# Pairwise products of gathered embeddings with a small tower: each of the first ten couples gathered when the one ahead has landed

## The chip, the cores and the metric

The kernel runs on one core of a Trainium2 chip. The metric is the device time of one execution in microseconds (us); lower is better. Everything is in fp32.

## The reference

```
e = jnp.stack([tbl_0[ids[:, 0]], ..., tbl_39[ids[:, 39]]], axis=1)   # 512 x 40 x 64
p = e[:, rowidx]                          # the 780 pairs i < j of 40 rows
q = e[:, colidx]
z = jnp.einsum('bie,fie,bif->bi', p, param, q)                       # 512 x 780
h = jnp.concatenate([z, dense_ctx], axis=1)                          # 512 x 796
h = jnp.maximum(h @ W_top1 + b_top1, 0.0)                            # 512 x 512
h = jnp.maximum(h @ W_top2 + b_top2, 0.0)                            # 512 x 256
y = h @ W_top3                                                       # 512 x 1
```

Every sample takes one row of 64 numbers out of each of 40 tables. Each pair of rows gets a number through a 64 x 64 matrix of its own (`param`, 780 of them), and the numbers go through a three-layer tower.

## The kernel before

The 512 samples are handled in two halves (s = 0, 1) of 256, and the 40 features in 20 couples (n = 0..19) of two features each, 2n and 2n+1. For a half and a couple four gathers are issued by POOL (`gather(s, f)`, twice, line 431): two features times two tiles of 128 samples. Each gather is an indirect DMA of 128 rows of 256 bytes, 32 KB, into `emb`. All four increment one semaphore, `gathered[s][n]`, by 16 on landing; a whole couple has landed when it is at 64 (`16 * 2 * PER`, PER = 2).

PE turns a couple (`turn_x`, line 468) into `xT` by two transposes through the bank `abank`, which ACT empties (line 680, 682). `turn_x` waits for the couple's semaphore. Couples 0 to 11 of the first half are turned one by one, all later ones two at a time (four transposes, "xx").

PE then works through 200 units. A unit is a product of turned features with matrices from `param` into one of three PSUM tiles `upsum`, followed by a multiplication on DVE into `prod` (line 658, 659, 665, semaphore `multiplied`). The stretch of units for a couple n pairs it with all features ahead of it, so it grows with n: 1 unit for couple 1, 5 for couple 9, 10 for couple 19 of the first half. Sums over the 64 elements are made in four ways: PE by a selector (T and C units, line 546, into `zbank`), ACT (S units, line 703), DVE (V units, line 639), or POOL halves a product first (H units, line 448, semaphore `halved`) and DVE sums the rest five units later.

What sets the order around the change:

- POOL's program is in order. After two small set-up operations it waits for the ids, then issues the 40 gathers of couples 0 to 9 of the first half without a wait. After them come, by unit number u, the gathers of the later couples (two for each half of five units, each behind a wait that `multiplied` has reached u) and the halvings of H units (behind a wait for their product). The gates of couples 10 to 13 are u = 6 to 23; the first halvings belong to units 14, 17, 22 and 24.
- PE's program is in order too. The turn of couple n stands ahead of its stretch, up to four units ahead for couples 8 to 11, and six or more for later ones. The turn of couples 12 and 13 stands after unit 29, the last of couple 10's stretch.
- SP issues the loads of `param` (`load`, line 397): three at the start, and the load for couple n+3 when PE has finished the stretch of couple n. They go from 96 KB (couple 1) to 1,248 KB (couple 19). After the seventh of them the small weights, W_top2 (512 KB) and the first W_top1 (1,792 KB, line 409) follow without a wait.
- The same 16 DMA engines carry the gathers and the loads.

The names that matter below: `GATHER_FIRST` = 10, the number of couples whose gathers stand ahead of the loop over units; `gather`, `turn_x`, `load`.

Of the kernel before, what the change touches and what calls it, by code (L numbers as in the profile page):

```python
# [31 lines left out]
TURN_BACK = 6  # L32
TURNS_BACK = [0, 0, 0, 0, 0, 0, 0, 0, 2, 2, 4, 4]
PAIRED_FROM = 12

GATHER_FIRST, GATHER_FROM, GATHER_STEP = 10, 6, 5

# [108 lines left out]
def pairwise_tower_kernel(nc, dense_ctx, ids, tables, param, W_top1, b_top1, W_top2, b_top2, W_top3, out):  # L146
# [4 lines left out]
    PER = BB // HALVES  # L151
# [74 lines left out]
    for q in range(1, NQ):  # L226
        s, n = stretches[q]["s"], stretches[q]["n"]
        at = stretches[q]["first"]
        if s == 1 or n >= PAIRED_FROM:
            if n % 2 == 0:  # L230
# [75 lines left out]
    with ExitStack() as ctx:  # L306
# [6 lines left out]
        def sem(name):  # L313
            return ctx.enter_context(nc.semaphore(name))
# [30 lines left out]
        gathered = [[sem(f"gathered{s}_{n}") for n in range(NC)] for s in range(HALVES)]  # L345
# [26 lines left out]
        def slot(u):  # L372
            return prod[:, u % SLOTS, :]
# [47 lines left out]
        @block.gpsimd  # L421
        def _(pool):
            pool.memset(ident[:], 0.0).then_inc(ident_zero, 1)
            pool.wait_ge(ident_zero, 1)
            pool.affine_select(out=ident[:], in_=ident[:], compare_op=ALU.not_equal, fill=1.0, base=0,
                               pattern=[[-1, P]], channel_multiplier=1).then_inc(ident_ready, 1)
            pool.wait_ge(ids_in, 16)

            def gather(s, f):
                for c in range(s * PER, (s + 1) * PER):  # L430
                    pool.indirect_dma_start(  # L431
                        emb[:, c, f, :], None, tables[f],
                        bass.IndirectOffsetOnAxis(ap=rows_id[:, c, f:f + 1].bitcast(U32), axis=0),
                    ).then_inc(gathered[s][f // 2], 16)

            for n in range(GATHER_FIRST):
                gather(0, 2 * n)
                gather(0, 2 * n + 1)
            for u in range(NU):
                for s, f in gather_at.get(u, []):  # L440

                    pool.wait_ge(multiplied, u)
                    gather(s, f)
                if units[u]["by"] == "H":

                    pool.wait_ge(multiplied, u + 1)
                    p = slot(u).rearrange("p (q h f) -> p q h f", h=2, f=E // 2)
                    pool.tensor_tensor(p[:, :, 0, :], p[:, :, 0, :], p[:, :, 1, :], ALU.add).then_inc(halved, 1)  # L448
# [340 lines left out]
```

## Time and profile before

| | us |
|---|---|
| median of 3 runs | 346.36 (344.58 to 348.38) |
| profiled execution | 347.48 |
| its span, first to last instruction | 345.7 |

| engine | busy us | share of the span |
|---|---|---|
| PE (matmul) | 304.5 | 88% |
| DVE | 260.8 | 75% |
| ACT | 231.3 | 67% |
| POOL | 217.4 | 63% |

The profile shows one execution. PE is the TensorE matmul, PEld its weight load, DVE VectorE, ACT ScalarE, POOL GpSimd, SP the engine that issues the large loads. "Busy" counts the instructions' own time: for a gather that is POOL's time to issue it, and not the transfer. Shares are averages over stages with different limits; the stretches and the chain of work that ended last tell them apart. Matmuls are pipelined, so their ends are modelled. "issue" is time in which an engine waited for nothing that the profile shows. Releasers are inferred from semaphore events.

### The profile page before, as it was taken

Reading aid. Unit: us, or ns where it says so; the run is one execution under the profiler, and the core shown is the slowest. Engines: PE = TensorE matmul, PEld = TensorE weight load, DVE = VectorE, ACT = ScalarE, POOL = GpSimd, SP = SyncE. Lnnn points to the kernel's source line nnn. Section 1 sums busy time; section 2 is a strip of 40 time slices with the busy share of each in tenths; the row PEclk is TensorE's granted clock in tenths of the full one; section 3 lists DMA queues with packets and bytes.
Section 4 is the critical chain, followed back from the end, with each engine's and each line's share of the span. In section 5 each row is a group of like instructions: output and inputs, shape, how many; then the busy total and the mean of one; then the engine's idle time right before and its main releaser. Section 6 shows DMA issues by size and latency. Waiting matters only on the chain.

```text
span 345.7 us, 7011 instructions
## 1 busy us (share of the span) xinstructions
PE 304.5 (88%) x2192; PEld 156.7 (45%) x2192; DVE 260.8 (75%) x278; ACT 231.3 (67%) x1783; POOL 217.4 (63%) x217
## 2 busy tenths in 40 slices
PE   0348837987999999999999999989999999999997
PEld 0123413443544444445654646554544534456665
DVE  0024773994999999999888697867789999986450
ACT  1000854675799779989835998893889988990003
POOL 5777777888688888888876867864686322220000
PEclk9999996998999999999999999999999999999999
DMA  3133584452444433411145453318433234000000
GB/s 78 27 77 94 147 288 147 150 144 94 126 139 141 154 95 95 156 33 35 25 121 139 133 159 99 123 47 322 143 126 123 58 123 149 2 1 3 0 2 0
DMA packets 12935, 35.57 MB, mean 103 GB/s; under 512 B 4705, under 2 KB 5985, under 8 KB 11618
## 3 DMA queue, kind: packets, MB, share of 16 engines
q1 hardware_dynamic: 7778, 29.88, 25.8%
q0 software_dynamic: 5120, 5.25, 7.5%
q8 instruction: 17, 0.28, 0.3%
q14 instruction: 20, 0.16, 0.1%
HBM read 35.12 MB, written 0.00 MB: 102 GB/s over the span
## 4 chain that ended last, share of the span: by engine, by line
PE 56%; issue 15%; DVE 14%; POOL 10%; ACT 3%; DMA 3%; DVEq 0%
PE upsum L596 18%; DVE prod L665 12%; PE upsum L591 11%; POOL emb L431 10%; PE zbank L546 9%; PE upsum L490 4%; PE abank L490 4%; PE abank L468 2%; ACT prod L703 2%; DMA emb<-tbl,rows_id 2%; PE upsum L558 2%; DVE z L639 2%; PE upsum L562 1%; PE abank L526 1%; PE upsum L615 1%
## 5 line engine op out<-in xcount | busy, mean ns | idle before, releaser
L703 ACT ACTIVATE prod<-prod 128x64 f32<-128x64 f32 x864 | 206.5, 243 | 7.2 <-DVE prod L665 6.5
L431 POOL DMA_INDIRECT emb<-tbl,rows_id x160 | 151.7, 948 | 52.0 <-issue 37.9
L703 ACT ACTIVATION_READ_ACCUMULATOR prod<-prod 128x1 f32 x864 | 163.7, 189 | 0.0
L665 DVE TENSOR_TENSOR prod<-upsum,emb 128x1024 f32<-128x1024 f32 x108 | 128.0, 1215 | 24.8 <-PE upsum L596 24.6
L596 PE MATMUL upsum<-w,xT 64*128 64x512 f32 x432 | 114.6, 630 | 3.6 <-DVE prod L665 2.6
L665 DVE TENSOR_TENSOR prod<-upsum,xT 128x1024 f32<-128x1024 f32 x72 | 85.7, 1215 | 24.2 <-PE upsum L591 24.1
L448 POOL TENSOR_TENSOR prod<-prod 128x512 f32<-128x512 f32 x51 | 65.0, 1277 | 38.8 <-DVE prod L665 38.2
L591 PE MATMUL upsum<-xT,w 64*128 64x256 f32 x576 | 78.4, 399 | 2.0 <-DVE prod L665 1.3
L591 PEld LDWEIGHTS upsum<-xT,w 64*128 64x128 f32 x576 | 54.8, 191 | 28.7 <-issue 13.6
L596 PEld LDWEIGHTS upsum<-w,xT 64*128 64x128 f32 x432 | 37.8, 189 | 48.0 <-issue 24.1
L546 PE MATMUL zbank<-prod,sel 128*32 128x256 f32 x696 | 50.8, 386 | 0.0
L468 PE MATMUL abank<-ident,emb 128*128 128x128 f32 x80 | 15.8, 311 | 29.4 <-DMA emb<-tbl,rows_id 25.5
L639 DVE TENSOR_REDUCE z<-prod 128x16 f32<-128x512 f32 (+1 forms) x54 | 38.0, 703 | 0.0
L546 PEld LDWEIGHTS zbank<-prod,sel 128*32 128x32 f32 x696 | 18.2, 109 | 36.3 <-issue 19.0
L658 DVE TENSOR_TENSOR prod<-upsum,xT 128x512 f32<-128x512 f32 x20 | 13.7, 683 | 25.1 <-PE upsum L563 25.1
L680 ACT ACTIVATE xT<-abank 128x256 f32<-128x256 f32 x12 | 4.6, 382 | 40.9 <-PE abank L468 40.9
L468 PEld LDWEIGHTS abank<-ident,emb 128*128 128x128 f32 x80 | 8.8, 150 | 43.1 <-issue 21.6
L695 ACT ACTIVATE zT<-zbank 128x256 f32<-128x256 f32 x6 | 2.3, 381 | 24.4 <-PE zbank L546 24.4
L682 ACT ACTIVATE xT<-abank 128x512 f32<-128x512 f32 x14 | 8.3, 593 | 13.1 <-PE abank L468 13.1
L558 PE MATMUL upsum<-xT,w 64*64 64x256 f32 x40 | 13.8, 427 | 2.1 <-ACT xT L680 1.9
L490 PE MATMUL abank<-zT,w 128*128 128x256 f32 (+1 forms) x56 | 13.9, 393 | 1.3 <-ACT xT L682 1.3
L490 PE MATMUL upsum<-zT,w 128*128 128x256 f32 (+1 forms) x56 | 13.9, 390 | 0.5 <-ACT zT L695 0.5
(42 smaller groups left out, 156.9 us busy)
## 6 DMA issues: line engine op xcount, KB each, us to landing
w<-W_top SPq DMA_DIRECT2D x2, 1792.0 KB, 9.4
emb<-tbl,rows_id POOLq DMA_INDIRECT x160, 2.5
w<-param SPq DMA_DIRECT2D x2, 1248.0 KB, 6.9
w<-param SPq DMA_DIRECT2D x2, 1152.0 KB, 5.0
w<-param SPq DMA_DIRECT2D x2, 1120.0 KB
w<-param SPq DMA_DIRECT2D x2, 1024.0 KB, 4.9
w<-param SPq DMA_DIRECT2D x2, 992.0 KB, 4.8
w<-param SPq DMA_DIRECT2D x2, 896.0 KB
```

Source lines behind the costliest of these rows:

```text
L431: pool.indirect_dma_start(emb[:, c, f, :], None, tables[f], bass.IndirectOffsetOnAxis(ap=rows_id[:, c, f:f + 1].bitcast(U32), axis=0),).th ...
L448: pool.tensor_tensor(p[:, :, 0, :], p[:, :, 0, :], p[:, :, 1, :], ALU.add).then_inc(halved, 1)
L468: last = pe.transpose(abank[:, x * PB + c * P:x * PB + (c + 1) * P], emb[:, s * PER + c, 2 * (n + x):2 * (n + x) + 2, :].rearrange("p i e ...
L490: return pe.matmul(to, w1[0:rows_of(s, g), g, m * P:(m + 1) * P], zT[0:rows_of(s, g), room(s, g), :], start=start, stop=stop)
L546: last = pe.matmul(zbank[t * QUAD:(t + 1) * QUAD, 0:PB], sel[:, QUAD - 2 - 2 * d["r"]:2 * QUAD - 2 - 2 * d["r"]], slot(u)[:, t * PB:(t + 1 ...
L558: pe.matmul(t[0:E, 0, 0:PB], ws[hi, 0:E], xT[hi, s, n - 1, :], start=True, stop=True)
L591: last = pe.matmul(tile(u)[:, h, x * PB:(x + 1) * PB], w[rows, x_load % W_SLOTS, base + x * P:base + (x + 1) * P], xT[rows, s, n, :], star ...
L596: last = pe.matmul(tile(u)[:, h, :], xT[rows, s, n, at:at + P], w[rows, x_load % W_SLOTS, base:base + BANK], start=True, stop=True)
L639: dve.tensor_reduce(z_view(u), v, AX_X, ALU.add).then_inc(reduced_v, 1)
L658: dve.tensor_tensor(to[:, 0:2 * PB], t[:, 0, :], xT[:, s, n - 1:n + 1, :].rearrange("p m b -> p (m b)"), ALU.mult)
L665: dve.tensor_tensor(to.rearrange("p (h q) -> p h q", h=2), t[:], f.broadcast_to([P, 2, BANK]), ALU.mult).then_inc(multiplied, 1)
L703: last = act.activation(ring[:, x * E:(x + 1) * E], ring[:, x * E:(x + 1) * E], ACT.Copy, accum_out=z_view(u)[:, x:x + 1])
```

## The change

POOL's loop over the first ten couples gets a wait ahead of every couple but the first: the four gathers of couple n are issued when all four of couple n-1 have landed. The gathers themselves, their order and everything on the other engines stay.

```diff
             for n in range(GATHER_FIRST):
+                if n > 0:
+
+                    pool.wait_ge(gathered[0][n - 1], 16 * 2 * PER)
                 gather(0, 2 * n)
                 gather(0, 2 * n + 1)
             for u in range(NU):
```

On POOL, from its first gather to its first halving, the program before holds these rows (a row is a line, an operation, its tiles and shape; "x39" is that many in a row, and in brackets are the semaphores waited for):

```order
L431 DMA emb<-tbl,rows_id 128x64 [waits ids_in]
L431 DMA emb<-tbl,rows_id 128x64 x39
L431 DMA emb<-tbl,rows_id 128x64 [waits multiplied]
L431 DMA emb<-tbl,rows_id 128x64
L431 DMA emb<-tbl,rows_id 128x64 [waits multiplied]
L431 DMA emb<-tbl,rows_id 128x64
```

In the changed program the same place on POOL begins like this; `gathered0_0` is the semaphore of couple 0 of the first half, and so on:

```order
L432 DMA emb<-tbl,rows_id 128x64 [waits ids_in]
L432 DMA emb<-tbl,rows_id 128x64 x3
L432 DMA emb<-tbl,rows_id 128x64 [waits gathered0_0]
L432 DMA emb<-tbl,rows_id 128x64 x3
L432 DMA emb<-tbl,rows_id 128x64 [waits gathered0_1]
L432 DMA emb<-tbl,rows_id 128x64 x3
L432 DMA emb<-tbl,rows_id 128x64 [waits gathered0_2]
L432 DMA emb<-tbl,rows_id 128x64 x3
```

The pattern goes on to `gathered0_8`, nine waits; then the gathers of couple 10 follow with their waits for `multiplied`, as before. No row moved, the row of 39 is cut into nine groups of four and the first three.

On PE nothing changes. The place at which it turns couples 12 and 13, in the program before, is this; the waits are those of the transposes:

```order
L546 MATMUL zbank<-prod,sel 32x256 [waits multiplied]
L546 MATMUL zbank<-prod,sel 32x256 x3
L468 MATMUL abank<-ident,emb 128x128 [waits abank_free,gathered0_13,gathered0_12]
L468 MATMUL abank<-ident,emb 128x128 x3
L558 MATMUL upsum<-xT,w 64x256 [waits multiplied,w_in1,abank_free]
```

The four transposes wait for two gathered couples and for the bank to be empty, and nothing in these rows moved.

## Rows read from the trace of the kernel before

**Rows 1.** The page: busy time by engine, and shares of the chain.

```profile
span 345.7 us, 7011 instructions
PE 304.5 (88%) x2192; PEld 156.7 (45%) x2192; DVE 260.8 (75%) x278; ACT 231.3 (67%) x1783; POOL 217.4 (63%) x217
PE 56%; issue 15%; DVE 14%; POOL 10%; ACT 3%; DMA 3%; DVEq 0%
```

**Rows 2.** Stretches: length, each engine's busy us, PEclk, DMA share, GB/s.

```profile
9.00:34.00 25.00, 14.48 (x72) 6.38 (x72) 5.85 (x8) 1.92 (x5) 18.90 (x21) 1.00 0.28 67
47.50:54.20 6.70, 0.11 (x2) 0.00 (x0) 1.95 (x3) 1.73 (x15) 5.18 (x6) 0.72 0.96 376
54.20:76.50 22.30, 22.22 (x164) 11.07 (x164) 18.39 (x19) 16.79 (x132) 18.10 (x19) 0.93 0.44 124
76.50:80.20 3.70, 0.00 (x0) 0.00 (x0) 2.43 (x3) 0.00 (x0) 3.17 (x3) 1.00 0.76 249
80.20:160.00 79.80, 77.18 (x566) 36.89 (x566) 74.88 (x79) 70.21 (x562) 65.94 (x64) 0.98 0.34 105
160.00:300.00 140.00, 136.90 (x988) 70.73 (x988) 121.33 (x131) 113.73 (x887) 87.20 (x84) 1.00 0.37 118
```

**Rows 3.** Timeline from the start: start, us, instruction, idle before it and releaser.

```profile
3.19 1.10 POOL L431 DMA_INDIRECT emb<-tbl,rows_id  x1 [1.72 <-DMA rows_id<-ids]
...
7.09 0.94 POOL L431 DMA_INDIRECT emb<-tbl,rows_id  x1 [0.30 <-issue]
8.34 0.94 POOL L431 DMA_INDIRECT emb<-tbl,rows_id  x1 [0.30 <-issue]
...
9.64 0.66 PE L468 MATMUL abank<-ident,emb 128*128 128x128 f32 x2 [9.64 <-DMA emb<-tbl,rows_id]
...
12.08 0.94 POOL L431 DMA_INDIRECT emb<-tbl,rows_id  x1 [0.30 <-issue]
```

**Rows 4.** Waits: who waited for whom, us, times, longest.

```profile
POOL prod L448 <- DVE prod L665: 38.2, 19, 5.6
PE abank L468 <- DMA emb<-tbl,rows_id: 25.5, 7, 9.6
POOL emb L431 <- DVE prod L665: 9.6, 13, 3.6
```

**Rows 5.** The chain that ended last, in order of time.

```profile
0.74 2.17 DMA rows_id<-ids
...
47.06 7.13 DMA emb<-tbl,rows_id
54.19 0.04 issue
54.23 0.69 PE abank L468 x2
...
76.46 3.80 issue
80.25 0.63 PE abank L468 x4
```

**Rows 6.** Timeline of POOL, couples 7 to 15 and the first halving.

```profile
42.06 0.95 POOL L431 DMA_INDIRECT emb<-tbl,rows_id  x1 [0.30 <-issue]
...
53.30 0.94 POOL L431 DMA_INDIRECT emb<-tbl,rows_id  x1 [0.30 <-issue]
...
63.01 1.27 POOL L448 TENSOR_TENSOR prod<-prod 128x512 f32<-128x512 f32 x1
...
75.55 0.94 POOL L431 DMA_INDIRECT emb<-tbl,rows_id  x1 [0.31 <-issue]
...
89.72 0.95 POOL L431 DMA_INDIRECT emb<-tbl,rows_id  x1 [0.30 <-issue]
```

**Rows 7.** Timeline of PE: turns of couples 1, 6, 7, 14/15.

```profile
14.48 0.69 PE L468 MATMUL abank<-ident,emb 128*128 128x128 f32 x2 [4.18 <-DMA emb<-tbl,rows_id]
39.49 0.44 PE L468 MATMUL abank<-ident,emb 128*128 128x128 f32 x2
44.56 0.44 PE L468 MATMUL abank<-ident,emb 128*128 128x128 f32 x2 [0.74 <-DMA emb<-tbl,rows_id]
98.06 0.66 PE L468 MATMUL abank<-ident,emb 128*128 128x128 f32 x4
```

**Rows 8.** Timeline of SP's loads; below, two sizes with us to landing.

```profile
17.66 0.33 SPq L397 DMA_DIRECT2D w<-param  x1
33.86 0.33 SPq L397 DMA_DIRECT2D w<-param  x1
39.50 0.33 SPq L397 DMA_DIRECT2D w<-param  x1
43.29 0.33 SPq L397 DMA_DIRECT2D w<-param  x1
45.56 0.52 SPq L409 DMA_DIRECT2D w<-W_top  x1
w<-W_top SPq DMA_DIRECT2D x2, 1792.0 KB, 9.4
w<-param SPq DMA_DIRECT2D x2, 480.0 KB, 3.5
```

**Rows 9.** Single gathers (at 17.07, 33.32, 39.56, 89.72): landing, us.

```profile
DMA to landing us min/median/max: 3.5/3.5/3.5
DMA to landing us min/median/max: 4.0/4.0/4.0
DMA to landing us min/median/max: 3.6/3.6/3.6
DMA to landing us min/median/max: 4.2/4.2/4.2
```

**Rows 10.** Stretches (columns as in rows 2), and two groups of PE.

```profile
52.00:54.00 2.00, 0.00 (x0) 0.00 (x0) 0.00 (x0) 0.00 (x0) 1.65 (x2) 0.50 0.86 346
58.00:60.00 2.00, 2.00 (x22) 0.94 (x22) 1.41 (x2) 1.16 (x10) 1.40 (x2) 1.00 0.57 88
46.48 1.13 PE L596 MATMUL upsum<-w,xT 64*128 64x512 f32 x4
54.85 2.08 PE L596 MATMUL upsum<-w,xT 64*128 64x512 f32 x4
```

**Rows 11.** All gathers, to landing where the trace has it.

```profile
DMA to landing us min/median/max: 2.3/2.5/6.2
```

## The prediction

> **What bounds the kernel now.** I read the page's busy shares first. PE is busy 88% of the span, which makes it look like the bound of the whole [rows 1]. But the chain that ended last gives 10% to POOL's gathers and 3% to DMA [rows 1], and the question is where these lie. The stretches say it: from 9 to 34 us PE is busy 14.48 of 25 us, from 47.5 to 54.2 it is all but idle, from 76.5 to 80.2 it does nothing; from 80.2 on it is busy 77.18 of 79.8 us and then 136.90 of 140 [rows 2]. So there are two regimes, and the border is near 80 us.
>
> In the first regime POOL sets the pace. Its forty free gathers start 1.25 us apart, each 0.94 us long with 0.30 us between them, and nothing else ends the gap [rows 3]. Four make a couple, so a couple costs 5.0 us. The couple has landed 2.4 us after its last gather starts, and PE turns it at once: the last gather of couple 0 starts at 7.09 and PE starts at 9.64; couple 1, 12.08 and 14.48 [rows 3]. The last landing I call T(n) for couple n: T(0) is about 9.57. PE's waits for gathers, 25.5 us in 7, lie here [rows 4].
>
> The chain leaves POOL at the gather that starts at 47.06 (the last of couple 8) and landed only 7.13 us later; from there PE works to 76.46, then stands 3.80 us labelled "issue", then transposes [rows 5]. That label hides a wait. The transposes at 80.25 are those of couples 12 and 13 (four in a row), whose last gather, the 56th of all, starts at 75.55 [rows 6]. PE is waiting for its landing, 4.67 us after the start. POOL has no free time between these points: from 53.30 (first gather of couple 10) to 75.55 it does 15 gathers of 1.25 us and three halvings of 1.27 us that add some 1.16 us each (one gap falls away), 22.2 us, and the distance is 22.25 [rows 6]. So from 3.19 to 75.55 every delay of POOL is a delay of the turn at 80.25. Behind it the next turns have room: couple 15's last gather starts at 89.72, landed 4.2 us later and is turned at 98.06 [rows 6, 7, 9].
>
> **The change, part by part.** No instruction is added but nine waits on POOL, ahead of the first gather of couples 1 to 9. Each wants the four gathers of the couple in front.
>
> *One wait.* Today the next gather starts 1.25 us after the last one of the couple. Now it starts after that one's landing (2.43 us) and POOL's release. The release is bounded by two rows: 0.28 us from the landing of the ids (0.74 + 2.17 = 2.91) to the first gather at 3.19, and 0.04 us for PE (54.19 to 54.23) [rows 3, 5]. I take the first, POOL's own. So a wait costs 2.43 + 0.28 - 1.25 = 1.46 us, and a couple takes 3.75 + 2.43 + 0.28 = 6.46 us for 5.0. Queued behind the wait on POOL are all later gathers and the halvings, and PE, DVE, ACT and SP's loads hang on those. Nine waits give 13.1 us. Nothing hides them, since POOL is the chain there.
>
> *Landings beside loads.* The 2.43 us hold only for a gather that flies alone. Those that start up to 0.6 us ahead of a load of param, or just behind one, land later: 3.5 us for the gather at 17.07 (load issued 17.66), 4.0 for that at 33.32 (load 33.86, itself 3.5 us to landing), 3.6 for that at 39.56 (load 39.50) [rows 8, 9]. Today such a landing delays nobody but PE; with the waits it delays POOL too, and stays. Loads are issued when PE has finished a stretch, 3.2 us behind the turn of couple 1 (17.66 - 14.48), 3.8 behind that of couple 6 (43.29 - 39.49) [rows 7, 8], and the last gather of the next couple would now start 4.0 us behind T(n): much closer to the load. By the distances between load and gather in today's rows the extra landing is between 0 and about 4.2 us in total up to couple 6 (0.4, 0.7, 0, 1.5, 1.6). Only half of the loads fall clearly on a last gather, so I take 2.2. Between them I read the other distances from the same two views. T(6) is then 9.57 + 6 x 6.46 + 2.2 = 50.5, today 39.49 [rows 7].
>
> *The weights of the tower.* The 1,792 KB load of W_top follows 6.07 us behind T(6) (45.56 against 39.49), is 9.4 us to landing, and the gathers issued in it land at its end, 8.63 us after its issue (54.19) [rows 5, 7, 8]. The load hangs on PE's progress, so it moves along: couple 8 lands at 50.5 + 6.07 + 8.63 = 65.2. Two undisturbed couples would take 12.9 of these 14.7 us, so part of the waiting cost is hidden in the transfer here.
>
> *From couple 9 to the turn of 12 and 13.* The last wait passes at 65.2; gather 41 starts at 65.2 + 0.28 + 5.0 = 70.5, now 53.30. POOL's 22.25 us of work follow without a gap if DVE is ahead of it; relative to couple 8's landing POOL is then 6.2 us later than now, so the units' progress that gathers and halvings wait for is there earlier. The 56th gather starts at 92.7. Its landing is 2.4 us alone or 4.67 beside the 864 KB load, as now; the load follows PE's last unit of couple 10's stretch, which DVE can only let through when the first halvings are in, about when this gather starts. I take 3.6. The turn is at 96.3 instead of 80.2: **16.1 us later**.
>
> *Behind the turn.* PE's 265 us after 80.25 are work on a bound that the change doesn't touch, and all of it is released relative to this turn. POOL stands at most 2.2 us later relative to it than now, against 4.1 us between couple 15's landing (89.72 + 4.2) and its turn [rows 6, 7, 9]. So nothing is added and nothing regained. The DMA rows lose nothing either: same bytes.
>
> Sum: the profiled execution took 347.48 us (span 345.7 and 1.8 around it) and would take 363.6. That execution is 1.1 us above the median, 346.36, so I forecast 346.36 + 16.1 = 362.5.
>
> The Trainium skill's page "DMA: Bandwidth & Descriptors", section "Anatomy of one DMA", gives a DMA from GpSimd about 2.0 us of fixed cost, most of it the receipt of the last write, with issue cheap beside it. An estimate by that page for 32 KB is 2.1 us, a wait then costs 1.1 us and nine of them 10 us: it too speaks against waiting between small DMAs. The trace has the duration, 2.4 us, so that is used.
>
> **The rivals.**
> *A: landings stay at 2.4 us.* If a gather spaced out by waits passes beside the loads, W_top's too, the shift is 13.1 us less the 2.2 us that the landing at 80.22 took too long: 10.9, or 357.3 us. For it: the gather at 42.06, 1.2 us ahead of a load (43.29), was followed by its turn at 44.56, 2.5 us on [rows 6, 7, 8]. Against it: 3.5, 4.0, 7.13. Chance 0.18. The same page's section "Queues, rings and completion order" says that each DMA engine goes round-robin between queues packet by packet, by which a small gather would not wait for the whole of a load; the 7.13 us disagree with the strong form of it.
> *B: POOL is not what the 3.80 us wait for.* Then only couple 8's landing counts: 61.3 to 65.2 for 54.19, 7 to 11 us, about 355.5 us. The label "issue" speaks for it; against it, the transposes' only other wait is a bank that ACT emptied long before. Chance 0.07.
> *C: PE's clock.* In the stall at couple 8 the granted clock fell to 0.50, which is 1.2 GHz, and was back at 1.00 only from 58 us on; four L596 took 2.08 us at 54.85 and 1.13 at 46.48 [rows 10]. More and longer waits ahead of couple 9 could keep PE at 1.2 GHz through couples 8 to 11, and its 22.3 us of work there [rows 2] would grow past POOL's 27.5 + 2.4; from 8 us of growth on it decides, and gives 20 to 24 us, 368 us. Chance 0.09.
> *D, the other side: not slower.* The mechanism would be slack: the waits disappear where POOL would have waited anyway. It waits 9.6 us for DVE ahead of gathers and 38.2 ahead of halvings [rows 4], but hardly any before 80 us. It decides if a landing comes within 0.97 us of the gather's start (1.25 - 0.28); the fastest seen took 2.3 [rows 11]. Or the landings of 7.13 and 4.67 us fall to 2.4 at no price, which gives 347.5 - 6.9 = 340.6. Together 0.04, about 346.
>
> **How the numbers follow.** My forecast has 0.62. Its own bounds are loads never or always in the way: T(6) 2.2 us down or 2 up, and the last landing 1.2 down or 1.1 up, so 359.1 to 365.6. To leave out no more than two tenths the range takes in A below and part of C above: 357.0 to 367.5. About 1% is what a measurement here can tell from no change. All cases but D lie over it: slower 0.95, same 0.03, faster 0.02.
>
> **What would show it.** Right: groups of four gathers with a gap ahead of the fifth of about 1.5 us more than 0.30, nine times; couple 8's turn at 63 to 67; couples 12 and 13 turned at 93 to 99; PE's stretch from there to the end as long as now (265 us, to 1 us). Landing of fourth gathers above 3 us in some couples. Wrong: no wait of PE ahead of the four transposes (B), L596 at 0.5 us a matmul and more between couples 9 and 12 (C), or PE idle for gathers behind couple 14, which would mean that POOL's lateness is carried on.

## The result, and the profile after

| | before | after |
|---|---|---|
| median of 4 runs, us | 345.48 | 363.73 |
| runs, us | 344.58 to 348.38 | 362.88 to 365.77 |
| profiled execution, us | 347.48 | 364.46 |
| its span, us | 345.7 | 362.7 |

The change makes the kernel slower: ratio 1.049, 95% interval 1.0436 to 1.0544 (the quotient of the two medians in the table is 1.053). The two profiled executions are 17.0 us apart, and that is the number that the traces have to explain. The medians are 18.2 us apart. Part of the difference between these two numbers is that the kernel before itself takes 343.6 to 344.6 us in some executions and 346 to 349 in others; the experiments point to a cause.

The page of the changed kernel. All engines do the same work as in [rows 1], PE with 6.7 us more of busy time (311.2 for 304.5), and DMA's share of the chain went from 3% to 9%:

```profile
span 362.7 us, 7011 instructions
PE 311.2 (86%) x2192; PEld 158.5 (44%) x2192; DVE 261.2 (72%) x278; ACT 231.2 (64%) x1783; POOL 217.3 (60%) x217
PE 50%; issue 14%; DVE 14%; DMA 9%; POOL 9%; ACT 3%; DVEq 0%
```

The timeline of POOL in the changed kernel (start, us, instruction, idle before it and its releaser) at the first gathers of couples 1, 2, 4, 9 and 10, and at the 56th gather. It answers [rows 3] and [rows 6]:

```profile
6.97 0.94 POOL L432 DMA_INDIRECT emb<-tbl,rows_id  x1 [0.30 <-issue]
9.63 0.94 POOL L432 DMA_INDIRECT emb<-tbl,rows_id  x1 [1.71 <-DMA emb<-tbl,rows_id]
...
16.05 0.94 POOL L432 DMA_INDIRECT emb<-tbl,rows_id  x1 [1.72 <-DMA emb<-tbl,rows_id]
...
29.65 0.94 POOL L432 DMA_INDIRECT emb<-tbl,rows_id  x1 [2.38 <-DMA emb<-tbl,rows_id]
...
65.52 0.94 POOL L432 DMA_INDIRECT emb<-tbl,rows_id  x1 [5.76 <-DMA emb<-tbl,rows_id]
...
70.51 0.94 POOL L432 DMA_INDIRECT emb<-tbl,rows_id  x1 [0.30 <-issue]
...
92.73 0.94 POOL L432 DMA_INDIRECT emb<-tbl,rows_id  x1 [0.30 <-issue]
```

A gather that follows its neighbour still starts 0.30 us after the end of it. The nine that wait stand idle for 1.65 to 5.76 us instead. The waits of POOL say it in one row, which has no counterpart before:

```profile
POOL emb L432 <- DMA emb<-tbl,rows_id: 20.1, 9, 5.8
```

20.1 us of waiting replace nine gaps of 0.30 us, which were there anyway; 17.4 us are new. Of these, 17.2 us are lateness against the kernel before, since POOL's first gather started 0.1 us earlier in this execution (3.08 us, before 3.19). The lateness builds up like this, in starts of a couple's first gather (and of the 56th gather, the last of couple 13):

| first gather of couple | before, us | after, us | later by |
|---|---|---|---|
| 1 | 8.34 | 9.63 | 1.3 |
| 4 | 23.32 | 29.65 | 6.3 |
| 8 | 43.31 | 55.07 | 11.8 |
| 9 | 48.31 | 65.52 | 17.2 |
| 10 | 53.30 | 70.51 | 17.2 |
| 56th gather | 75.55 | 92.73 | 17.2 |

The stretches of the changed kernel, cut at the same events as [rows 2] (length; PE, PEld, DVE, ACT, POOL busy us; granted clock, DMA share, GB/s). The border of the two regimes moved from 80.2 to 97.2 us, and behind it the rows are those of before: 77.20 of 79.8 us and 136.90 of 140 for PE.

```profile
57.50:65.30 7.80, 0.41 (x2) 0.00 (x0) 1.71 (x3) 2.02 (x18) 1.89 (x2) 0.71 0.81 316
65.30:93.50 28.20, 25.54 (x164) 12.00 (x164) 18.43 (x19) 16.78 (x132) 22.56 (x23) 0.84 0.35 101
93.50:97.20 3.70, 0.03 (x4) 0.00 (x0) 2.50 (x3) 0.00 (x0) 3.21 (x4) 1.00 0.81 257
97.20:177.00 79.80, 77.20 (x566) 36.78 (x566) 74.98 (x79) 70.19 (x562) 66.08 (x65) 0.98 0.34 105
177.00:317.00 140.00, 136.90 (x988) 70.72 (x988) 121.37 (x131) 113.72 (x887) 87.15 (x84) 1.00 0.38 118
```

The chain that ended last now goes through the landing of couple after couple, where [rows 5] had one. These are the last gathers of couples 1, 4, 7 and 8, and PE's stall ahead of couples 12 and 13:

```profile
13.38 2.41 DMA emb<-tbl,rows_id
...
33.40 2.33 DMA emb<-tbl,rows_id
...
52.48 2.34 DMA emb<-tbl,rows_id
58.81 6.45 DMA emb<-tbl,rows_id
...
93.53 3.71 issue
```

And the turn of couples 12 and 13 on PE is at 97.23 (80.25 before), 17.0 us later, with the same stall of 3.7 us ahead of it:

```profile
97.23 0.63 PE L472 MATMUL abank<-ident,emb 128*128 128x128 f32 x4 [3.71 <-issue]
```

From there to the end of the span it is 265.5 us, and before it was 265.5 us too. So all of the difference is made ahead of this turn, and the experiments test whether it is POOL's lateness.

### The profile page after: what moved, and what is told of

It reads as the page before. It is cut to its first block, busy times and chain, and to the rows that moved or that the text cites. A ratio compares the mean times of both kernels' runs of the same rounds, so it can differ in the third digit from the quotient of the medians.

```text
span 362.7 us, 7011 instructions
## 1 busy us (share of the span) xinstructions
PE 311.2 (86%) x2192; PEld 158.5 (44%) x2192; DVE 261.2 (72%) x278; ACT 231.2 (64%) x1783; POOL 217.3 (60%) x217
## 4 chain that ended last, share of the span: by engine, by line
PE 50%; issue 14%; DVE 14%; DMA 9%; POOL 9%; ACT 3%; DVEq 0%
PE upsum L600 16%; DVE prod L669 12%; PE upsum L595 11%; DMA emb<-tbl,rows_id 9%; POOL emb L432 8%; PE zbank L550 8%; PE upsum L494 4%; PE abank L494 4%; ACT prod L707 2%; PE abank L472 2%; DVE z L643 2%; PE upsum L562 2%; PE upsum L566 1%; PE abank L530 1%; PE upsum L619 1%
## 5 line engine op out<-in xcount | busy, mean ns | idle before, releaser
L600 PE MATMUL upsum<-w,xT 64*128 64x512 f32 x432 | 117.4, 642 | 5.7 <-DVE prod L669 2.6
L595 PE MATMUL upsum<-xT,w 64*128 64x256 f32 x576 | 80.8, 408 | 2.0 <-DVE prod L669 1.3
L595 PEld LDWEIGHTS upsum<-xT,w 64*128 64x128 f32 x576 | 56.2, 196 | 29.9 <-issue 14.7
L600 PEld LDWEIGHTS upsum<-w,xT 64*128 64x128 f32 x432 | 37.9, 190 | 50.9 <-issue 24.1
L550 PE MATMUL zbank<-prod,sel 128*32 128x256 f32 x696 | 52.5, 396 | 0.0
```

The costliest lines, as they stand in the source:

```text
L550: last = pe.matmul(zbank[t * QUAD:(t + 1) * QUAD, 0:PB], sel[:, QUAD - 2 - 2 * d["r"]:2 * QUAD - 2 - 2 * d["r"]], slot(u)[:, t * PB:(t + 1 ...
L595: last = pe.matmul(tile(u)[:, h, x * PB:(x + 1) * PB], w[rows, x_load % W_SLOTS, base + x * P:base + (x + 1) * P], xT[rows, s, n, :], star ...
L600: last = pe.matmul(tile(u)[:, h, :], xT[rows, s, n, at:at + P], w[rows, x_load % W_SLOTS, base:base + BANK], start=True, stop=True)
```

## The experiments

The theory is that POOL's gathers are the chain up to the turn of couples 12 and 13, and that a wait on POOL costs what the landing and POOL's release take beyond the issue time that covers them. The rivals are that PE's own work sets that turn (B of the prediction), that every wait costs the same wherever it stands, and that spacing or the waiting instruction itself costs. Each ratio is against the kernel before on the same chip, whose median stands beside it. The first four edits are edits of the changed kernel.

### Waits, but for the couple two ahead

```diff
-                if n > 0:
+                if n > 1:
-                    pool.wait_ge(gathered[0][n - 1], 16 * 2 * PER)
+                    pool.wait_ge(gathered[0][n - 2], 16 * 2 * PER)
```

> Each of couples 2 to 9 waits for the couple two ahead (eight gathers in a row at most): eight waits instead of nine, each met by a gather that started 6.25 us earlier. Theory (a wait costs the landing less the issue time that covers it): at a landing of 2.4 us every wait is already met, so POOL's starts stay at 1.25 us, the turn of couples 12 and 13 stays at 80.2 us and the time at that of the kernel before, within 1 us. Even beside a load, where a gather took up to 4.2 us to land, the cover is enough. Rival (the waiting instruction itself costs, or spacing the gathers out does): part of the 17 us shows here too, from 2 us up.

346.52 us median against 346.96, ratio 0.9984 (0.9928 to 1.004). POOL's 56th gather starts at 75.53 (75.55 before), the turn is at 80.28. Eight waits that are met cost nothing, so the price is not in the instruction. Nothing is spaced out here either, so this run says nothing of spacing by itself.

### The same nine waits, two gathers later

```diff
                 gather(0, 2 * n)
                 if n > 0:
                     pool.wait_ge(gathered[0][n - 1], 16 * 2 * PER)
                 gather(0, 2 * n + 1)
```

(The wait stood ahead of both gathers.)

> The same nine waits, each moved behind the first two gathers of its couple (six gathers in a row at most). Theory: two gathers cover 2.5 us more, so a wait costs only what the landing of the couple in front takes beyond about 3.5 us. That is nothing for couples 0 to 7 and 3.4 us for couple 8, which lands 7.1 us after its last gather because W_top1 is in flight: the turn of couples 12 and 13 is 3 to 4 us later, 349 to 350 us. Rival (each wait costs whatever stands ahead of it): above 355 us.

350.94 us median against 346.96, ratio 1.0127 (1.0025 to 1.0229). Of the nine waits the trace has a single one left, that for couple 8:

```profile
POOL emb L432 <- DMA emb<-tbl,rows_id: 3.7, 1, 3.7
```

Couple 9's first gather starts at 48.27 (48.31 before), couple 10's at 56.69 (53.30), and the 56th at 78.89, 3.3 us later. The turn came at 82.82, 2.6 us later, since its landing was 0.8 us shorter. The eight other waits are covered by the 2.5 us of issue that now stand in front of them. The profiled executions are 3.6 us apart (351.11 and 347.48). The other 1.0 us lies behind the turn: over the six us that follow it PE was granted a clock of 0.53, where the kernel before had 0.72, and the next turn is 18.8 us away and not 17.8. The expected 349 to 350 us left this out.

### Only the wait ahead of couple 9

```diff
-                if n > 0:
+                if n == 9:
```

> Only the wait ahead of couple 9 stays. Theory: this one wait costs 7.13 + 0.26 - 1.25 = 6.1 us on POOL, since couple 8 lands behind W_top1; couple 9's first gather starts at 54.4 instead of 48.3. The turn of couples 12 and 13 is then 4 to 6 us later (the landing of the last gather, 4.67 before, may fall to 2.4): 350 to 352 us. Rival (the nine waits cost the same each, 17 / 9 = 1.9 us): 347.5 us. Rival B of the prediction (PE's own work sets the turn of 12 and 13): couple 8 lands as before, so nothing is lost and the time is that of before.

352.53 us median against 346.96, ratio 1.0186 (1.0083 to 1.0288). POOL's timeline, couple 9's first gather and the 56th:

```profile
53.62 0.94 POOL L432 DMA_INDIRECT emb<-tbl,rows_id  x1 [5.78 <-DMA emb<-tbl,rows_id]
...
80.82 0.94 POOL L432 DMA_INDIRECT emb<-tbl,rows_id  x1 [0.30 <-issue]
```

Both are 5.3 us later than before. The turn was at 84.57, 4.3 us later, as the last landing took 3.7 us and not 4.67. One wait of nine costs POOL 5.3 of 17.2 us, so the waits do not cost the same each.

### Only the waits ahead of couples 1 to 4

```diff
-                if n > 0:
+                if 0 < n < 5:
```

> Only the waits ahead of couples 1 to 4 stay. Theory: couple 4's first gather starts at 29.7 as in the changed kernel (23.3 before), 6.3 us later, POOL keeps this lateness without adding to it, and the turn of couples 12 and 13 comes 6 us later: 351 to 352.5 us. With the run that keeps only the wait ahead of couple 9, and the four waits between at some 1.4 us each, that makes the 17 us. Rival (early lateness is caught up before the turn of couples 12 and 13, since couple 8 waits for W_top1 anyway): under 349 us.

353.2 us median against 346.96, ratio 1.0186 (1.0066 to 1.0306); four waits cost about as much as the one ahead of couple 9. POOL's timeline, first gathers of couples 4 and 8 and the 56th gather:

```profile
29.95 0.94 POOL L432 DMA_INDIRECT emb<-tbl,rows_id  x1 [2.43 <-DMA emb<-tbl,rows_id]
...
49.91 0.94 POOL L432 DMA_INDIRECT emb<-tbl,rows_id  x1 [0.30 <-issue]
...
82.11 0.94 POOL L432 DMA_INDIRECT emb<-tbl,rows_id  x1 [0.30 <-issue]
```

They are 6.6 us late at couple 4, at couple 8 and at the 56th gather alike. Lateness on POOL is neither caught up nor does it grow. With 5.3 us for the wait ahead of couple 9 and 5.4 for the four ahead of couples 5 to 8 (from the starts in the table above, 55.07 - 43.31 less 29.65 - 23.32), it makes 17.3 us; the changed kernel has 17.2. No run holds these four alone. The end is less exact than POOL: here the last landing took 3.5 us and the turn came at 85.69, 5.4 us late.

### The tower's weights later, without and with the waits

```diff
-                if x == W_SLOTS + 6:
+                if x == W_SLOTS + 12:
```

W_top1, W_top2, W_top3 and the biases are now loaded at 96.7 to 98.6 us in the first kernel and at 110.9 to 112.8 in the second (the expectation has 115). In the first kernel this is the only edit, in the second it stands beside the nine waits.

> The kernel before, with the tower's weights (W_top1, W_top2, W_top3 and the biases) loaded six loads of param later, near 115 us instead of 45 us; they are needed only near 190 us. Couple 8 should land about 2.5 us after its last gather (49.6) instead of 7.1 (54.2). Theory (POOL's gathers are the chain up to the turn of couples 12 and 13): POOL did not wait for that landing, its 56th gather stays at 75.5, so the turn stays between 78 and 80.3 and the time gains 0 to 2 us although PE's stall of 6.6 us is gone. Rival B of the prediction (PE's work from couple 8 on sets that turn): the gain is 4 to 5 us.

> The changed kernel (all nine waits) with the same later load of the tower's weights. Theory: here POOL does wait for couple 8, so its landing (6.4 us after the last gather in the changed kernel) counts in full. It falls to 2.5 us, couple 9's first gather starts at about 61.5 instead of 65.5, and the time falls by 4 us, to 359 to 360 us: one edit that is worth 4 us with the waits and 0 to 2 without. Rival: the same gain in both.

Without the waits: 347.01 us against 346.88, ratio 1.0047 (1.0009 to 1.0085), no gain. PE's turns of couple 8 and of couples 12 and 13 in it:

```profile
49.50 0.44 PE L468 MATMUL abank<-ident,emb 128*128 128x128 f32 x2 [1.03 <-DMA emb<-tbl,rows_id]
...
79.67 1.09 PE L468 MATMUL abank<-ident,emb 128*128 128x128 f32 x4 [3.72 <-issue]
```

Couple 8 is turned 4.7 us earlier, PE's stall of 6.6 us is down to 1.0, and the turn of 12 and 13 moves by 0.6 us only. The time went into waiting for POOL at another place: POOL reaches its first halving at 62.99 us, behind its gathers (63.01 before), DVE stands 4.34 us for it, and PE 2.35 us for DVE. Rival B, by which 4 to 5 us should have been gained, falls.

With the waits, couple 8's last gather landed in 2.40 us and not 6.45, and couple 9 starts at 61.83 and not 65.52:

```profile
61.83 0.94 POOL L432 DMA_INDIRECT emb<-tbl,rows_id  x1 [1.72 <-DMA emb<-tbl,rows_id]
```

The turn of 12 and 13 is at 93.61, 3.6 us earlier, and the profiled executions are 3.6 us apart (360.83 and 364.46). The median is 361.4 us against 346.88, ratio 1.0483 (1.0408 to 1.0559). From 363.73 that is 2.3 us, less than the 4 expected; the changed kernel was not run again beside this one. The waits turned a transfer that had been beside the chain into a part of it.

### The turn of couples 12 and 13 three units later

```diff
-                place(min(at, stretches[q + 1]["first"] - 1) - TURN_BACK - (2 if s == 1 and n < 6 else 0), ("xx", s, n), down=True)
+                place(min(at, stretches[q + 1]["first"] - 1) - (3 if s == 0 and n == 12 else TURN_BACK) - (2 if s == 1 and n < 6 else 0), ("xx", s, n), down=True)
```

> The kernel before, with the turn of couples 12 and 13 three units later in PE's order (three units ahead of its stretch instead of six). Theory: the 3.6 to 3.8 us that PE stands ahead of this turn are the landing of the 56th gather, so PE does units 30 to 32 in that time and the stall all but goes; the gain is 2 to 3.8 us as far as POOL, which stands later relative to PE, does not hold up the halved sums or couples 14 and 15 (4.1 us of room). Rival (the stall is something that the profile calls issue, a bank or a load of param): it moves along with the turn, no gain.

On the kernel before: 343.71 us against 346.88, ratio 0.9948 (0.991 to 0.9986), all twelve runs within 343.56 to 343.81. The turn is at 80.62 with nothing ahead of it:

```profile
80.62 0.66 PE L468 MATMUL abank<-ident,emb 128*128 128x128 f32 x4
```

So the event that PE waited for did not move along with the turn, as a wait for the bank would have done. That it is the landing of the 56th gather, the runs with a later load for couple 13 show below.

> Both edits on the kernel before: tower weights later, and the turn of couples 12 and 13 three units later. Theory: with PE no longer bound to POOL at unit 30, an earlier couple 8 can be used, up to what POOL and DVE allow; 3 to 5 us under the kernel before in all. Rival (POOL's pace holds at couples 14 and 15 instead): no more than the late turn alone.

With the later weights on top: 343.67 us against 346.88, ratio 0.9956 (0.9918 to 0.9995), the same. The earlier couple 8 still buys nothing, so the expectation that it could be used fails. The trace shows what takes it, which is POOL's pace again. POOL issues gather after gather without a gap and then makes its first halving, DVE waits for it to sum the rest, and PE waits for DVE:

```profile
62.91 1.28 POOL L448 TENSOR_TENSOR prod<-prod 128x512 f32<-128x512 f32 x1
64.22 0.69 DVE L639 TENSOR_REDUCE z<-prod 128x16 f32<-128x512 f32 x1 [3.58 <-POOL prod L448]
65.89 2.90 PE L596 MATMUL upsum<-w,xT 64*128 64x512 f32 x8 [1.98 <-DVE prod L659]
```

In the late-turn kernel without the later weights this halving starts at 62.95, and neither DVE nor PE waits there.

### The load of param for couple 13 one unit later

```diff
-                    sp.wait_ge(u_ready, stretches[loads[x - W_SLOTS]]["end"])
+                    sp.wait_ge(u_ready, stretches[loads[x - W_SLOTS]]["end"] + (1 if x == W_SLOTS + 9 else 0))
```

(The load now follows unit 30 and not 29. Unit 30 is behind the turn, so the load moves behind it, from 75.50 to 79.74 us. The expectation speaks of two units and of 82 us.)

> The kernel before, with the load of param for couple 13 (864 KB) issued two units later: behind PE's unit 31 (near 82 us) and not behind unit 29 (75.5 us, 0.05 us from the start of the 56th gather). Theory: the 56th gather then flies alone, lands at 78.0 and not at 80.2, PE stands 1.5 us and not 3.8 ahead of the turn of couples 12 and 13 and keeps its clock: the turn at 78 and the time at 343.5 to 345 us, near the lowest runs of the kernel before, whose runs go from 343.6 to 348.8. If the tie of this load with this gather is also what makes those runs differ, the runs of this kernel lie within 1 us. Rival (the landing is slow for another reason): turn at 80.2, spread as before.

> The changed kernel with the same later load for couple 13. In it the 56th gather starts at 92.73, 0.17 us behind that load (92.56), and landed in 4.4 us. Theory: it lands in 2.4 us, the turn of couples 12 and 13 is at 95.2 and not 97.2, and the time 2 to 4 us lower, 360 to 362 us. Rival: no change, 363.7.

On the kernel before: 343.72 us against 346.88, ratio 0.9934 (0.9901 to 0.9968), all twelve runs within 343.59 to 344.25. PE's timeline has the turn at 78.06 and behind it eight L596:

```profile
78.06 0.63 PE L468 MATMUL abank<-ident,emb 128*128 128x128 f32 x4 [1.60 <-issue]
79.63 1.99 PE L596 MATMUL upsum<-w,xT 64*128 64x512 f32 x8
```

The stretch of six us behind the turn (columns as above, the granted clock is 1.00):

```profile
78.00:84.00 6.00, 5.93 (x48) 3.33 (x50) 4.58 (x7) 5.27 (x39) 4.98 (x5) 1.00 0.54 172
```

In the kernel before, the same eight L596 take half as long again:

```profile
82.41 3.04 PE L596 MATMUL upsum<-w,xT 64*128 64x512 f32 x8
```

and the six us behind the turn have a granted clock of 0.72:

```profile
80.20:86.20 6.00, 5.95 (x34) 2.56 (x34) 2.62 (x4) 4.52 (x34) 4.96 (x5) 0.72 0.12 25
```

The gather landed in 2.5 us and not 4.67. That gives 2.2 us directly, and PE, which stood 1.60 us and not 3.80, kept its clock at 1.00 where it had been 0.72; the distance from this turn to the next fell from 17.8 to 16.2 us (98.06 - 80.25, 94.23 - 78.06). Together 3.8 us. That the second part is the clock, and not the moved load, is borne out by the next run: there the same load is moved on the changed kernel, PE stood 2.62 us, its clock over the six us behind was 0.72 as before, and the distance stayed at 17.75 us.

It also bears on the spread of the kernel before: its runs lie near 343.7 or at 346 to 349, and where the load and the gather no longer fall together (here) or PE no longer waits for the landing (the late turn), all lie near 343.7. The profiled execution of before, 347.48, has both events within 0.05 us. None of its short executions was profiled, so it is inferred that in them the gather landed early enough.

On the changed kernel: 361.88 us against 346.88, ratio 1.0468 (1.0398 to 1.0538), where the changed kernel had 363.73. The gather starts at 91.46 and the turn is at 94.05; it landed in 2.5 us (4.4 in the changed kernel). Of the 3.2 us that the turn is earlier, 1.9 come from this landing and 1.3 were there on POOL before. In this run couple 7's last gather started 0.2 us behind a 608 KB load of param and took 3.9 us to landing, and couple 8's started 5.8 us into W_top1 and took 3.1; in the changed kernel they took 2.3 and 6.4.

### Fewer halvings ahead of the 56th gather

```diff
-SHARES = [(0, 0.55, 0.35, 0.1, 0.0), (14, 0.42, 0.33, 0.0, 0.25)]
+SHARES = [(0, 0.55, 0.35, 0.1, 0.0), (24, 0.42, 0.33, 0.0, 0.25)]
```

On top of the later weights and the later turn.

> The kernel before with the tower weights later, the turn of couples 12 and 13 three units later, and no halvings on POOL below unit 24 (DVE sums these units whole, or PE by the selector): three halvings of 1.27 us less ahead of the 56th gather. Theory (POOL sets the pace up to 80 us): the 56th gather starts 2.5 to 3.5 us earlier, at 72 to 73 us, and part of it reaches the end: 341 to 343 us, if DVE, busy 9.3 of 10 us there, bears the longer sums. Rival (DVE is the next bound): 343.7 us as with the two edits alone, or more.

340.85 us against 346.88, ratio 0.9854 (0.9806 to 0.9901), the runs within 340.81 to 341.02. This lies below every run of both kernels. The 56th gather starts at 72.00, 3.5 us earlier, and the next bound took less of it than feared: against the two edits alone (343.67) 2.8 us reach the end.

> The fastest kernel so far (tower weights later, late turn of couples 12 and 13, no halvings below unit 24) with the load of param for couple 13 issued behind PE's unit 33 instead of unit 29. In that kernel this load (72.14 us) again ties with the 56th gather (72.00), which landed in 5.6 us, and PE stands 1.14 us ahead of the turn. Theory: the gather lands at 74.5, the 1.14 us go, and the time falls from 340.8 to 339.7 us. Rival (the next bound, DVE at 10 of 10 us from 80 us on, takes the gain): 340.8 us.

The load of couple 13 moved behind unit 33 in that kernel (the `+ 1` above as `+ 4`) gave 341.06 us against 348.37, ratio 0.9817 (0.9763 to 0.9871), on another chip; set against the 340.85 it is no gain. The gather landed in 3.7 us, less than 5.6 but not the 2.4 expected, though no load was issued between 65.46 and 78.45 us; what made it late is open. The turn is 1.0 us earlier, with no stall, and at the next turn all of it is gone:

```profile
76.69 0.65 PE L468 MATMUL abank<-ident,emb 128*128 128x128 f32 x4
90.78 0.66 PE L468 MATMUL abank<-ident,emb 128*128 128x128 f32 x4
```

(77.73 and 90.90 without this edit.) PE no longer stands for POOL at this turn, and the work behind it decides. Which engine that is was not separated.

## Why the prediction was right, step by step

The time was forecast as 362.5 us and came out as 363.73; from profile to profile the sum gave 16.1 us and the traces have 17.0. The medians are 18.2 us apart, and the sum is 2.1 us short of that; with before's own spread of 344.58 to 348.38 the profiles are the better test.

- **POOL is the chain up to 80 us.** Right. POOL's 17.2 us at the 56th gather arrive as 17.0 at the turn and 17.0 at the end, and lateness put in by four waits or by one stays on POOL unchanged.
- **The label "issue" is a landing.** Right. The later turn made the stall vanish, and the later load for couple 13 shortened it from 3.80 to 1.60 us, with the landing. Rival B fell with them and with the later weights.
- **One wait costs 1.46 us.** Right. Undisturbed ones cost 1.41 us (1.71 of idle for 0.30), and POOL is released 0.26 us behind the landing (13.38 + 2.41 = 15.79, start 16.05), taken as 0.28.
- **Landings beside loads, 2.2 us up to couple 6.** Too high. The last gathers of couples 1 to 6 landed in 2.4, 2.5, 3.1, 2.3, 2.4 and 2.4 us, 0.5 us in all above six times 2.43. Couple 6 was turned at 48.52 and not at 50.5. The distances between turn and load were taken from the kernel before, and two of them grew by what PE's slower matmuls took: 6.0 us for couple 4 where they had been 4.3, 5.3 for couple 6 where they had been 3.8. Behind the turn of couple 6 the granted clock was 0.70 over 5.3 us (1.00 before), and eight L595 took 1.92 us where the same eight (L591 then) had taken 1.03; behind that of couple 4 four L600 took 2.08 us and not 1.13. So most last gathers were through before the load came.

```profile
48.50:53.80 5.30, 4.81 (x21) 2.33 (x24) 3.23 (x4) 4.19 (x33) 3.77 (x4) 0.70 0.35 107
51.89 1.92 PE L595 MATMUL upsum<-xT,w 64*128 64x256 f32 x8
42.22 1.03 PE L591 MATMUL upsum<-xT,w 64*128 64x256 f32 x8
```

(The last line is of the kernel before.)

- **W_top1 follows 6.07 us behind couple 6's turn, couple 8 lands 8.63 us after it.** Both a little short: the load was issued at 56.12, 7.6 us behind, and the landing came 9.1 us after it. The 1.5 us that the load came later are the 1.5 us by which couple 6's distance grew, the same slip with the other sign, and the two cancel: couple 8 landed at 65.26, 65.2 had been worked out. That this term met its number is luck, its form was right: one wait of 5.76 us.
- **From couple 9 to the turn.** Right: couple 10's first gather at 70.51 (70.5 worked out), the 56th at 92.73 (92.7). Its landing was taken as 3.6 us, between two bounds, and took 4.4; with 0.1 us elsewhere this is the 0.9 us that the sum was short. The load for couple 13 was issued at 92.56, a tie as in the kernel before.
- **Nothing behind the turn.** Right, to 0.1 us. It is not assured: in two of the variants (the waits for the couple two ahead, and the nine waits two gathers later) about 1 us was lost there to the clock.
- **Rival C, the clock.** It set in but did not decide: 65.3 to 93.5 us has a granted clock of 0.84 (0.93 before) and PE busy 25.5 us (22.2) for the same 164 matmuls. That is 3.3 us of the 6.7 us by which PE's busy time grew. PE still stood 3.71 us ahead of the turn. What the clock did change is the distances between turn and load above.
- **Rival A, landings of 2.4 us beside loads.** It fell at W_top1: couple 8's last gather took 6.45 us, and 2.40 when the load was moved away, with the turn 3.6 us earlier. Beside the loads of param it was nearer the truth than the 2.2 us of the sum.
- **D, slack on POOL.** It fell with the nine gaps: none is shorter than 1.65 us.
- **What was not foreseen:** DVE waited 3.6 us for POOL's first halving, once, in a stretch at whose end PE still stood for the gathers, as it did in the kernel with only the later weights (4.34 us).

## What to carry to other kernels

Before a wait is put on an engine that issues transfers, the question is what covers the landing: here the 1.25 us of one gather left 1.4 us open at every wait, those of three left nothing unless a large load was in flight, and one wait behind such a load cost more than three others (5.5 us against 1.4 each). On a chain every such wait is paid in full, and transfers that had run beside the chain are put into it. A stall called "issue" ahead of an instruction with a DMA's semaphore is worth an experiment that moves the instruction.

## What the runs showed of the hardware

In five kernels the 56th gather, 32 KB, started within 0.2 us of the 864 KB load of param, and it took 4.4 to 5.6 us to land (4.7 before, 4.4 in the changed kernel, 5.6 with fewer halvings). With the load moved away it took 2.5 us in two kernels and 3.7 in a third, so the load is not the only thing that delays it. A last gather issued 1.5 to 2.7 us into the 1,792 KB load took 6.4 to 7.1 us, one issued 5.8 us into it 3.1: both kinds landed 8 to 9 us behind the issue of the load.

The later load alone took 3.7 us off the kernel before, from profile to profile. The part of it that is not the landing, 1.6 us, was not in the prediction: PE kept its clock at 1.00 over the six us behind a stall of 1.6 us, and was granted 0.72 behind stalls of 1.98, 2.62 and 3.80 us (a mean between its two levels, 1.2 and 2.4 GHz) and 0.56 and 0.53 behind stalls of 3.59 and 3.94 us. At 0.72 the way to the next turn is 1.6 us longer than at 1.00, at 0.53 to 0.56 it is 2.5 to 2.7 us longer.
